# Last two attentions of an 8-core decoder: scores from float32 32-row blocks instead of stacked bfloat16 parts

## The chip, the cores and the metric

The kernel runs on all eight cores of one Trainium2 chip, one launch, one batch element per core, with no communication between cores. The metric is device time in microseconds (us) of the slowest core. Engines: TensorE (PE, with its weight loads as PEld), VectorE (DVE), ScalarE (ACT), GpSimd (POOL), SyncE (SP, which only issues DMAs here). SBUF is the on-chip memory of 128 partitions, PSUM the matmul result memory, here used as banks of 512 float32 per partition.

## The reference, cut to what matters

A decoder of two layers on x [8, 256, 128], a layernorm after every step. The change touches the second layer's two attentions. "d" is self-attention with leaky ReLU on its projections and 64 value columns a head, "e" is causal cross-attention over a context:

```python
# d: 16 heads of 8 (q, k) and 64 (v) columns, T = 256
cp = leaky_relu(x @ Wc.T + bc); q, k, v = split(cp)
attn = softmax(einsum('bqhd,bkhd->bhqk', q, k) / sqrt(8))
x = layernorm(x + x + leaky_relu(einsum('bhqk,bkhd->bqhd', attn, v) @ Wo.T + bo))
# e: 16 heads of 8 columns, 256 queries, 256 keys of the context, causal
Q, K, V = x @ Wq.T + bq, ctx @ Wk.T + bk, ctx @ Wv.T + bv
attn = softmax(where(causal, einsum('bhqd,bhkd->bhqk', Q, K) / sqrt(8), -inf))
x = layernorm(x + einsum(attn, V) @ Wo.T + bo)
# f: x = layernorm(x + bitlinear(relu(bitlinear(x, w_fc) + gate * low_rank)**2, w_proj))
```

## The kernel before

`decoder` (L1959) runs, one after another, `mixers` (first layer's attentions, all eight batches), `moe` (L192, stage "c"), `attention` for "d" and for "e" (L1540), and `ffn_layer` (L1886). Each is a `Block`: five instruction streams written out by hand, ordered by semaphores, with a barrier of all engines between stages. Nothing is planned by a program in d, e and f. `Held.load` (L132) issues the loads of all weights of d, e and f on SP near the start of moe (L267).

In `attention` PE turns x (L1750), ACT copies it out, PE projects q (and in d k) and ACT adds the bias (L1640). To get float32-like scores from bfloat16 matmuls, DVE splits q and k into three bfloat16 parts each (`split_parts`, L1385), SP writes them to DRAM (L1605), waits, and reads them back as stacks of 48 rows a head pair (`load_stack`, L1356): six DMAs for q and six for k. Half of the heads lie in partitions 0 to 63, half in 64 to 127, so that two score matmuls with 48 rows can stand beside each other on PE. For e the keys come from the context and not from x; `ContextKeys` (L1393) projects, splits and stacks them while d runs.

The softmax goes over the scores twice. First by query ("maxima", L1769): eight units of 128 queries and four heads, 1024 PSUM columns each, two buffers; DVE reduces each to four maxima (L1705). PE turns the maxima (L1791), ACT negates them into `nmT` (L1645), SP writes them as a 49th row of the q stack (L1615). Then by key (`by_key`, L1800): four head groups g, two key tiles each, scores with the maximum already subtracted by row 49; ACT takes the exponential (L1663). `outputs` (L1822) multiplies by the values in float32, four heads beside each other as 32-column blocks of PE, and in d collects the sums of the exponentials (L1838); ACT copies the result out (`keep`, L1665). In e a bfloat16 matmul with the identity adds the causal mask to each unit (L1786, L1818). PE goes `by_key(g+1)`, then `outputs(g)`.

Between these stand tasks for later: the four value projections of d (L1759) with their bias and leaky ReLU on DVE (`zv`, `V`, L1690 and L1692), the ternary weights of f (`FfnWeights.ternary`, L1496, then `turn`, L1528, one half in d and one in e), and the context's keys and values (`project`, L1420). In d, DVE does the values and the ternary weights while the stacks are on their way.

Of the kernel before, what the change touches and what calls it, by code (L numbers as in the profile page):

```python
# [17 lines left out]

F32 = mybir.dt.float32
BF16 = mybir.dt.bfloat16  # L20
I32 = mybir.dt.int32
ALU = mybir.AluOpType
# [60 lines left out]
class Held:  # L83


    def __init__(self, nc, ctx, w, name, tags):
# [4 lines left out]
        for tag in tags:  # L91
# [9 lines left out]
            if tag in ("d", "e"):  # L101
                self.add(tag, f"{tag}_bq", [P, 1])
                self.add(tag, f"{tag}_bk", [P, 1])
                self.add(tag, f"{tag}_bv", [P, 1024 if wide else P], spread=True)
# [23 lines left out]

    def __getitem__(self, name):
        return self.tiles[name]  # L130

    def load(self, eng, *tags):  # L132

        for tag in tags:
            for dst, src in self.loads[tag]:
                eng.dma_start(dst[:], src).then_inc(self.full[tag], 16)
# [1219 lines left out]
def load_stack(sp, src, dst, which, full):  # L1356

    for half in range(2):
        half_rows = slice(HALF * half, HALF * half + HALF)
        for at, n, part in BLOCKS:
            rows = slice(HALF * half + at * HD, HALF * half + (at + n) * HD)
            if which == "q":
                block = src[part, half_rows].rearrange("(d h) n -> d (h n)", d=HD).unsqueeze(0)\
                    .broadcast_to([n, HD, PAIRS * S])
            else:
                block = src[0:n, half_rows].rearrange("c (d h) n -> c d (h n)", d=HD)
            sp.dma_start(dst[rows].rearrange("p h n -> p (h n)"), block).then_inc(full, 16)  # L1370

STACK_IN = 16 * 2 * len(BLOCKS)
ONES_IN = 16 * 2


def ones_rows(sp, w, kst, full):

    for half in range(2):  # L1380
        row = HALF * half + STACK
        sp.dma_start(kst[row:row + 1], w["ones_row"]).then_inc(full, 16)


def split_parts(dve, link, src, rest, parts, done):  # L1385

    link(dve.tensor_copy(parts(0), src))
    link(dve.tensor_tensor(rest, src, parts(0), ALU.subtract))
    link(dve.tensor_copy(parts(1), rest))
    dve.tensor_tensor(parts(2), rest, parts(1), ALU.subtract).then_inc(done, 1)  # L1390


class ContextKeys:  # L1393


    def __init__(self, nc, ctx, w, held):
        sc = self.sc = Scope(nc, ctx, "ctx_keys")
        self.w, self.held = w, held
        self.ctxT = sc.sb("ctxT", [P, S])
        self.z, self.rest = sc.sb("z", [P, S]), sc.sb("rest", [P, S])  # L1400
        self.parts = sc.sb("parts", [P, PARTS, S], BF16)
        self.kst = sc.sb("kst", [P, PAIRS, S], BF16)
        self.V = sc.sb("V", [P, TT, H, 32])
        self.dram = nc.dram_tensor("ctx_keys_dram", (PARTS, P, S), BF16).ap()
        (self.ctx_in, self.cleared, self.k_full, self.z_done, self.v_full, self.v_done, self.chain, self.parts_done,
         self.parts_out, self.stack_in) = (sc.sem(n) for n in (
             "ctx_in", "cleared", "k_full", "z_done", "v_full", "v_done", "chain", "parts_done", "parts_out",
             "stack_in"))

    def load(self, sp):  # L1410
        sp.dma_start(self.ctxT[:], self.w["ctxT"][0]).then_inc(self.ctx_in, 16)
        ones_rows(sp, self.w, self.kst, self.stack_in)
# [7 lines left out]
    def project(self, pe, k_bank, v_bank):  # L1420
        self.held.wait(pe, "e")
        pe.wait_ge(self.ctx_in, 16)
        pe.matmul(k_bank[:, 0:S], self.held["e_wk"][:, :], self.ctxT[:, :], start=True, stop=True)\
# [6 lines left out]
    def keep(self, act, k_bank):  # L1430
# [3 lines left out]
            .then_inc(self.z_done, 1)  # L1434

    def split(self, dve, v_bank):
        ch = Chain(dve, self.chain)
        dve.wait_ge(self.z_done, 1)
        split_parts(dve, ch.link, self.z[:, :], self.rest[:, :], lambda c: self.parts[:, c, :], self.parts_done)
# [7 lines left out]

    def stack(self, sp):
        sp.wait_ge(self.parts_done, 1)
        sp.dma_start(self.dram.rearrange("c p n -> p c n"), self.parts[:]).then_inc(self.parts_out, 16)  # L1450
        sp.wait_ge(self.parts_out, 16)
        load_stack(sp, self.dram, self.kst, "k", self.stack_in)

    def wait_banks_free(self, eng):

        eng.wait_ge(self.z_done, 1)
        eng.wait_ge(self.v_done, TT)


class FfnWeights:  # L1460
# [20 lines left out]
    def low_rank(self, pe, bank):  # L1481
# [3 lines left out]
            .then_inc(self.bv_full, 1)  # L1485
        pe.wait_ge(self.bv_done, 1)
# [53 lines left out]
def attention(nc, x_all, w, held, tag, ffn, context):  # L1540
# [7 lines left out]
    NV = 4 if wide else 0  # L1548
    NZ = 2 if wide else 1
    UNITS = NG * TT  # L1550
    own = slice(0, TT)
    with ExitStack() as ctx:
        sc = Scope(nc, ctx, tag)
        A = sc.ps("A", [P, 2, 512])
        Sc = sc.ps("Sc", [P, 2, 1024])
        O = sc.ps("O", [P, C, 512 // C])
        Zc = sc.ps("Zc", [P, 512])
        wq, wo, bo, bq = (held[f"{tag}_{n}"] for n in ("wq", "wo", "bo", "bq"))
# [3 lines left out]
        z, rest = sc.sb("z", [P, NZ, S]), sc.sb("rest", [P, NZ, S])  # L1562
        zl = sc.sb("zl", [P, NZ, S]) if wide else z
        parts = sc.sb("parts", [P, NZ, PARTS, S], BF16)
        dram = nc.dram_tensor(f"{tag}_parts_dram", (NZ, PARTS, P, S), BF16).ap()
        qst = sc.sb("qst", [P, PAIRS, S], BF16)
        kst = sc.sb("kst", [P, PAIRS, S], BF16) if wide else context.kst
        V = sc.sb("V", [P, TT, H, 64]) if wide else context.V
        mx, nmT = sc.sb("mx", [P, TT, H]), sc.sb("nmT", [H, S], BF16)
        E = sc.sb("E", [P, 4, GJ, S])  # L1570
# [5 lines left out]
        else:  # L1576
# [4 lines left out]
        (consts, xres_done, x_turned, xT_done, z_full, z_done, leaky_done, chain, parts_done, parts_out, stack_in,  # L1581
         v_full, v_read, v_done, max_full, max_done, row_full, nm_done, mrow, scores, exp_done, pv_done, kept, rz_done,
         head_full, head_read, on_done, turned, hT_done, out_full, ve_done, rstd_done, spare) = (
            sc.sem(n) for n in (
                "consts", "xres_done", "x_turned", "xT_done", "z_full", "z_done", "leaky_done", "chain", "parts_done",
                "parts_out", "stack_in", "v_full", "v_read", "v_done", "max_full", "max_done", "row_full", "nm_done",
                "mrow", "scores", "exp_done", "pv_done", "kept", "rz_done", "head_full", "head_read", "on_done",
                "turned", "hT_done", "out_full", "ve_done", "rstd_done", "spare"))


        v_banks = [Sc[:, 1, 0:512], Sc[:, 1, 512:1024], A[:, 1, :], Zc[:, :]]

        def n_keys(qt):

            return P if causal and qt == 0 else S

        with nc.Block() as block:

            @block.sync
            def _(sp):  # L1600
                if wide:
                    ones_rows(sp, w, kst, stack_in)
# [6 lines left out]
                if wide:  # L1609
# [459 lines left out]
```

## Time and profile before

| what | value |
|---|---|
| runs of the kernel before | 603.06, 607.86, 596.31 us; median 603.06 |
| profiled execution, slowest core (7), first to last instruction | 597.3 us |
| all eight cores of that execution | 575.5 to 597.3 us |
| PE, DVE, ACT, POOL busy (core 7) | 408.9, 353.9, 231.7, 174.8 us |

For the profiled execution the page gives the span and no separate time; the median of the runs is 5.8 us above that span. All rows in this document are of core 7, in us from the start of its span. A row of the timeline has the start, the length, engine, line, operation, output<-inputs, shapes, the count of merged instructions and in brackets the idle time before and who ended it. One float32 matmul shows as two instructions (two passes over the same columns); a bfloat16 matmul as one. `48*128` after an operation is the rows and columns of PE that it uses. PEclk 0.50 is TensorE's level of 1.2 GHz, 1.00 is 2.4 GHz.

### The profile page before, as it was taken

How to read it: one execution, taken by the hardware profiler on the slowest of the kernel's cores; microseconds unless marked ns; L12 is line 12 of the kernel's file. 1: busy time of each engine (PE TensorE's matmuls, PEld its weight loads, DVE VectorE, ACT ScalarE, POOL GpSimd, SP SyncE). 2: the span in 40 equal slices, each digit the busy share in tenths (PEclk: the TensorE clock that was granted, in tenths of full speed). 3: DMA queues.
4: the chain of work that ended last, by engine and by line, in shares of the span. 5: the costliest groups of instructions: out<-in, count | busy, mean ns of one | idle time of the engine just before them, and what ended most of it. 6: DMA issues, size and time to landing. Idle time of an engine off the chain costs nothing. (4 is left out here: it accounts for less than half of the span.)

```text
span 597.3 us, 9809 instructions; the slowest of 8 cores (575.5 to 597.3 us)
## 1 busy us (share of the span) xinstructions
PE 408.9 (68%) x3339; PEld 240.7 (40%) x3339; DVE 353.9 (59%) x1111; ACT 231.7 (39%) x467; POOL 174.8 (29%) x204
## 2 busy tenths in 40 slices
PE   5324466266987988969699499999976427833753
PEld 3112233123343434423244497787755203521222
DVE  3223286389687898957472269889863762245212
ACT  1144336144766574645366233334322003400230
POOL 1044255244233222211000159888831000000000
PEclk9756557567899899998799699999979755975587
DMA  6455566357353112111100271111110200000000
GB/s 198 90 152 151 167 170 164 107 151 259 111 143 98 61 37 69 40 54 46 37 2 1 46 214 31 41 54 36 54 45 1 57 33 27 15 14 27 1 1 9
DMA packets 43632, 45.00 MB, mean 75 GB/s; under 512 B 3636, under 2 KB 36646, under 8 KB 43200
## 3 DMA queue, kind: packets, MB, share of 16 engines
q1 hardware_dynamic: 43008, 42.19, 24.9%
q10 hardware_dynamic: 576, 2.20, 1.1%
q8 instruction: 27, 0.44, 0.3%
q14 instruction: 21, 0.17, 0.1%
HBM read 38.59 MB, written 5.70 MB: 74 GB/s over the span
## 5 line engine op out<-in xcount | busy, mean ns | idle before, releaser
L1124 DVE CUSTOM_DVE_ANT_0 m_masked_out<-m_ring,m_maskq 128x256 bf16<-128x256 f32 x256 | 90.9, 420 | 42.1 <-PE m_ring L1269 41.3
L1014 ACT ACTIVATE m_E<-m_Sc 128x1024 f32<-128x1024 f32 x64 | 62.5, 1021 | 47.4 <-PE m_Sc L1299 47.4
L421 PE MATMUL c_L<-held_c_phi,c_xT 128*128 128x128 f32 x512 | 64.3, 281 | 0.7 <-ACT c_xT L297 0.7
L421 PEld LDWEIGHTS c_L<-held_c_phi,c_xT 128*128 128x128 f32 x512 | 62.9, 197 | 3.5 <-ACT c_xT L297 1.1
L963 ACT ACTIVATE m_W<-m_W,m_bs 128x128 f32<-128x128 f32 (+1 forms) x128 | 46.5, 443 | 23.3 <-POOL m_W L900 23.3
L1269 PE MATMUL m_ring<-m_bk,m_bq 48*128 48x256 bf16 x256 | 27.5, 309 | 40.1 <-DMA m_bk<-m_b_parts 28.3
L318 ACT ACTIVATE c_E<-c_L 128x1024 f32<-128x1024 f32 x32 | 32.8, 1024 | 52.2 <-PE c_L L430 50.2
L355 DVE TENSOR_REDUCE c_M<-c_L 128x128 bf16<-128x1024 f32 x32 | 38.7, 1209 | 17.1 <-PE c_L L421 17.1
L900 POOL TENSOR_TENSOR m_W<-m_W,m_future 128x1024 f32<-128x1024 f32 x16 | 37.7, 2354 | 35.7 <-DMA m_W<-gates_g_dram 35.7
L280 POOL TENSOR_TENSOR c_half_sum<-c_E 128x512 f32<-128x512 f32 x32 | 40.5, 1266 | 17.8 <-ACT c_E L318 16.1
L1299 PE MATMUL m_Sc<-m_maskk,held_identb 128*128 128x512 bf16 x128 | 42.6, 418 | 0.0
L1312 PE MATMUL m_ring<-m_E,m_bV 128*32 128x256 f32 x512 | 35.3, 394 | 0.4 <-issue 0.4
L1269 PEld LDWEIGHTS m_ring<-m_bk,m_bq 48*128 48x128 bf16 x256 | 9.2, 100 | 60.3 <-DMA m_bk<-m_b_parts 29.7
L334 DVE RECIPROCAL c_Rz<-c_Zs 128x128 f32<-128x128 f32 x32 | 30.1, 941 | 0.0
L1296 PE MATMUL m_Sc<-m_bq,m_bk 49*128 49x256 bf16 x256 | 27.2, 292 | 4.1 <-DMA m_bq<-m_nmT 3.7
L1055 DVE SCALAR_TENSOR_TENSOR m_W<-m_Sc,m_W 128x1024 f32<-128x1024 f32 x16 | 19.5, 1220 | 17.7 <-PE m_Sc L1193 17.5
L281 POOL TENSOR_TENSOR c_half_sum<-c_half_sum 128x256 f32<-128x256 f32 x32 | 23.3, 728 | 2.5
L1193 PE MATMUL m_Sc<-m_aq,m_ak 48*128 48x128 bf16 (+1 forms) x128 | 11.9, 309 | 17.0 <-issue 16.2
L907 POOL TENSOR_TENSOR mb_rstd<-mb_ve,mb_half 128x2 f32<-128x2 f32 x8 | 5.6, 696 | 53.9 <-DVE mb_ve L164 53.9
L1124 DVE DVE_READ_ACCUMULATOR2_ANT m_mx<- 128x1 f32 x256 | 21.2, 83 | 0.0
L884 POOL TENSOR_TENSOR m_zu<-m_z,m_bparts 128x512 f32<-128x512 f32 x8 | 10.0, 1254 | 36.3 <-ACT m_bparts L989 36.3
L887 POOL TENSOR_TENSOR m_bparts<-m_zu,m_bparts 128x512 bf16<-128x512 f32 x8 | 9.3, 1159 | 37.7 <-ACT m_bparts L941 37.5
(296 smaller groups left out, 763.1 us busy)
## 6 DMA issues: line engine op xcount, KB each, us to landing
m_W<-gates_g_dram SPq DMA_DIRECT2D x8, 1024.0 KB, 7.8
m_W<-gates_g_dram SPq DMA_DIRECT2D x8, 512.0 KB, 10.2
c_We<-in_c_W SPq DMA_DIRECT2D x16, 256.0 KB, 2.9
m_b_parts<-m_bparts SPq DMA_DIRECT2D x8, 384.0 KB, 3.0
m_a_parts<-m_aparts SPq DMA_DIRECT2D x8, 192.0 KB, 4.0
m_bq<-m_b_parts SPq DMA_DIRECT2D x16, 96.0 KB
m_bk<-m_b_parts SPq DMA_DIRECT2D x16, 96.0 KB
m_xT<-in_xT SPq DMA_DIRECT2D x4, 256.0 KB, 7.0
```

The lines of the kernel that those rows point to most:

```text
L280: ch.link(pool.tensor_tensor(half_sum[:], e[:, 0:4], e[:, 4:8], ALU.add))
L318: act.activation(E[:, u % KEPT], L[:, u % RING], ACT.Exp).then_inc(exp_done, 1)
L334: dve.reciprocal(Rz[:, u % 4], Zs[:, u % 4]).then_inc(rz_done, 1)
L355: dve.tensor_reduce(M[:, u % RING], L[:, u % RING].rearrange("p b n -> p n b"), AX.X, ALU.max)
L421: mm = pe.matmul(L[:, u % RING, b, :], xT[:, b, tt * P:(tt + 1) * P], phi[:, c * P:(c + 1) * P], start=b % 4 == 0, stop=True, skip_group_c ...
L900: pool.tensor_tensor(W[b % NW][:, :, cols], W[b % NW][:, :, cols], future[:, :].unsqueeze(1).broadcast_to([P, NH, P]), ALU.add)\
L963: ins = act.activation(W[b % NW][:, h, cols], W[b % NW][:, h, cols], ACT.Exp, bias=bs[:, b % 2, kt, h:h + 1], scale=-1.0)
L1014: act.activation(E[:, (2 * g + kt) % 4, :, :], Sc[:, i, :].rearrange("p (j q) -> p j q", j=GJ), ACT.Exp, scale=SCALE).then_inc(pair_free[i ...
L1124: ins = dve.tensor_tensor_reduce(masked_out[:, i, c, :], src[:, c * S:c * S + S], maskq[:, qt, :], 1.0, -BIG, ALU.add, ALU.max, accum_out= ...
L1269: mm = pe.matmul(dst[:, c * S:(c + 1) * S], q[rows, 2 * g + c, qt * P:(qt + 1) * P], k[rows, 2 * g + c, :], start=True, stop=True)
L1299: mm = pe.matmul(Sc[:, i, 512 * half:512 * half + 512], identb[:, :], maskk[:, kt].rearrange("p c q -> p (c q)"), start=False, stop=True, ...
L1312: mm = pe.matmul(dst[32 * j:32 * j + 32, 0:S], bV[b % NB][:, kt, GJ * g + j, :], E[:, (2 * g + kt) % 4, j, :], start=kt == 0, stop=kt == 1 ...
```

## The change

The stacks, the three parts, their DRAM round trips and the row 49 go. Instead wq and wk (and their biases, now loaded by four small DMAs each) are permuted so that head 4g+j of q and k lies in the 32-row block j, at eight rows of it. For each group g a copy `kz[:, g]` of k is made that is zero outside the rows of group g (multiplied by a 0/1 column `of_group`). A score matmul then contracts the whole 32-row block j of q with the block j of `kz[:, g]` in float32. Four PSUM banks, one a block j, replace the two buffers of 1024.

- Maxima: 16 units (g, j) instead of 8, each with both query tiles: two float32 matmuls; DVE reduces 512 columns (d) or 384 (e; the third segment is folded into the second by `fold`).
- The maxima are written into a 128-row tile so that a plain transposition puts them into the row that `pick` then spreads: one bfloat16 matmul per key tile subtracts the maximum (`rows.pick`), in place of row 49. Groups 0 to 2 are turned first (after 12 units), the last group by `turn_last`, which stands behind `by_key(0)`; on ACT `keep_rows(1)` stands ahead of `exps(0)`.
- By key: for each j two key tiles; in d the loop is key tile outside, j inside; in e j is outside and the identity matmul of the causal mask follows each j. The exponential is taken per j (512 or 384 columns).
- Moved: POOL permutes wq and wk at d's start (`order_weights`), the values of d go between the groups of the maxima on PE and DVE, the ternary weights behind the maxima on DVE, their transposition (`ffn.turn`) into the loop at g = 2 on PE, and the context's projection from between the passes to behind d's `spread` matmuls.

```diff
+class HeadRows:
...
+    def order_weights(self, pool, names):
+        for name in names:
+            self.held.wait(pool, name[0])
+            for f in range(2):
+                cols = slice(HALF * f, HALF * f + HALF)
+                pool.tensor_copy(self.weights[name][:, cols].rearrange("p (c g d) -> p c g d", c=2, g=NG),
+                                 self.held[name][:, cols].rearrange("p (d g c) -> p c g d", d=HD, g=NG))\
+                    .then_inc(self.weights_done, 1)
...
+    def maxima(self, dve, scores, g, j):
+        return dve.tensor_reduce(self.mx[:, g // (NG - 1), 0:scores.shape[1], 32 * j + g], scores, AX.X, ALU.max)
...
+    def turn(self, pe, n, bank):
+        for qt in range(TT):
+            mm = pe.transpose(bank[:, qt * P:(qt + 1) * P], self.mx[:, n, qt, :], self.held["ident"][:, :])
+        return mm
+    def keep(self, act, n, bank):
+        return act.activation(self.nm[:, n, :], bank[:, 0:S], ACT.Copy, scale=-1.0)
...
-                sp.wait_ge(parts_done, 1)
-                sp.dma_start(dram.rearrange("t c p n -> p (t c) n"), parts[:].rearrange("p t c n -> p (t c) n"))\
-                    .then_inc(parts_out, 16)
-                sp.wait_ge(parts_out, 16)
-                load_stack(sp, dram[0], qst, "q", stack_in)
...
+                if wide:
+                    rows.order_weights(pool, ("d_wk", "d_wq"))
+                    rows.clear(pool)
+                    rows.order_weights(pool, ("e_wk", "e_wq"))
...
+                keep_rows(0)
+                keep_rows(1)
                 exps(0)
...
                 for u in range(UNITS):
+                    g, j = u // GJ, u % GJ
+                    if u >= GJ:
+                        pe.wait_ge(max_done, u - GJ + 1)
...
+                    for qt, (at, keys) in enumerate(BY_QUERY):
+                        mm = pe.matmul(Sc[:, j, at:at + keys], q[rows_of(j), qt * P:(qt + 1) * P], kz[rows_of(j), g, 0:keys],
+                                       start=at == 0, stop=not causal, skip_group_check=True)
                     if causal:
+                        mm = pe.matmul(diagonals(j), identb[:, :], held["causal_q"][:, :, 0, :],
+                                       start=False, stop=True, skip_group_check=True)
...
+                def score_by_key(g, j, kt):
+                    at, nq = BY_KEY[kt]
+                    nm = rows.nm[:, 0 if g < NG - 1 else 1, :]
+                    pe.matmul(Sc[:, j, at:at + nq], kz[rows_of(j), g, kt * P:(kt + 1) * P], q[rows_of(j), S - nq:S],
+                              start=at == 0, stop=False, skip_group_check=True)
+                    return pe.matmul(Sc[:, j, at:at + nq], rows.pick[rows_of(j), g, :], nm[rows_of(j), S - nq:S],
+                                     start=False, stop=not causal, skip_group_check=True)
...
                 def by_key(g):
+                    if wide:
+                        for kt in range(TT):
+                            for j in range(GJ):
+                                if kt == 0:
+                                    wait_bank(g, j)
+                                mm = score_by_key(g, j, kt)
+                                if kt == 1:
+                                    mm.then_inc(scores, 1)
+                    else:
+                        for j in range(GJ):
+                            wait_bank(g, j)
+                            for kt in range(TT):
+                                score_by_key(g, j, kt)
+                            pe.matmul(diagonals(j), identb[:, :], held["causal_k"][:, :, 0, :],
+                                      start=False, stop=True, skip_group_check=True).then_inc(scores, 1)
...
+                by_key(0)
+                turn_last()
...
                 for g in range(NG):
+                    if g == 2:
+                        pe.wait_ge(nm_done, 2)
                     if g + 1 < NG:
                         by_key(g + 1)
+                    if g == 2:
+                        ffn.turn(pe, 0 if wide else 1, A[:, 0, :])
                     outputs(g)
```

## Rows read from the trace of the kernel before

**Rows 1.** Timeline of PE, DVE and ACT: landmarks of d and e
```profile
485.49 1.03 PE L1779 MATMUL d_Sc<-d_kst,d_qst 48*128 48x256 bf16 x8 [14.74 <-DMA d_kst<-d_parts_dram]
...
500.24 3.77 ACT L1663 ACTIVATE d_E<-d_Sc 128x1024 f32<-128x1024 f32 x4 [0.95 <-PE d_Sc L1811]
...
518.13 1.77 DVE L1713 RECIPROCAL d_Rz<-d_Zc 128x128 f32<-128x128 f32 x2 [16.88 <-PE d_Zc L1838]
...
546.03 0.40 PE L1779 MATMUL e_Sc<-ctx_keys_kst,e_qst 48*128 48x128 bf16 x4 [12.52 <-DMA e_qst<-e_parts_dram]
...
560.33 0.61 PE L1811 MATMUL e_Sc<-e_qst,ctx_keys_kst 49*128 49x256 bf16 x4 [2.11 <-DMA e_qst<-e_nmT]
...
572.47 0.38 ACT L1667 ACTIVATE e_Os<-e_O 128x256 f32<-128x256 f32 x1 [0.98 <-PE e_O L1832]
```

**Rows 2.** Windows of d and e: busy us (count) by engine, PEclk, DMA share, GB/s
```profile
499.40:506.70 7.30, 6.21 (x57) 2.57 (x60) 1.76 (x6) 3.77 (x4) 0.00 (x0) 0.50 0.17 48
...
546.00:556.70 10.70, 8.06 (x48) 2.12 (x48) 7.37 (x8) 0.00 (x0) 0.00 (x0) 0.50 0.01 2
560.30:564.60 4.30, 3.93 (x24) 1.06 (x24) 0.00 (x0) 2.15 (x3) 0.00 (x0) 0.50 0.00 0
564.60:568.20 3.60, 3.60 (x33) 1.30 (x36) 0.00 (x0) 2.12 (x4) 0.00 (x0) 0.50 0.00 0
```

**Rows 3.** Timeline: the projections of d and e and their biases
```profile
462.98 1.22 PE L1753 MATMUL d_Sc<-d_xT,later_d_wq 128*128 128x256 f32 x2 [0.54 <-ACT d_xT L1637]
...
465.09 0.47 ACT L1640 ACTIVATE d_z<-d_Sc,later_d_bk 128x256 f32<-128x256 f32 x1 [0.38 <-PE d_Sc L1755]
...
533.56 0.47 ACT L1640 ACTIVATE e_z<-e_Sc,later_e_bq 128x256 f32<-128x256 f32 x1 [1.31 <-PE e_Sc L1753]
```

**Rows 4.** Groups by line and shape: busy us, mean ns | idle before
```profile
L1705 DVE TENSOR_REDUCE d_mx<-d_Sc 128x4 f32<-128x1024 f32 x8 | 9.1, 1217 | 5.0 <-PE d_Sc L1779 5.0
...
L1692 DVE SCALAR_TENSOR_TENSOR d_V<-d_zv 128x512 f32<-128x512 f32 x4 | 2.8, 692 | 0.1
L1705 DVE TENSOR_REDUCE e_mx<-e_Sc 128x4 f32<-128x512 f32 x4 | 2.7, 683 | 5.1 <-PE e_Sc L1786 5.1
...
L1663 ACT ACTIVATE e_E<-e_Sc 128x512 f32<-128x512 f32 x4 | 2.4, 592 | 0.0
```

**Rows 5.** Groups of POOL by shape; SP's timeline in moe
```profile
L282 POOL TENSOR_TENSOR c_Zs<-c_half_sum 128x128 f32<-128x128 f32 x32 | 14.7, 458 | 2.5
...
353.92 0.42 SPq L136 DMA_DIRECT2D later_f_gate<-in_f_gate  x1
365.02 6.78 SPq L265 DMA_DIRECT2D c_We<-in_c_W  x2
```

**Rows 6.** Timeline: 32-column float32 blocks, weight loads at 1.2 GHz, matmuls at 2.4 GHz
```profile
503.20 0.20 PEld L1832 LDWEIGHTS d_O<-d_E,d_V 128*32 128x32 f32 x4 [0.23 <-issue]
503.63 0.20 PEld L1832 LDWEIGHTS d_O<-d_E,d_V 128*32 128x32 f32 x4 [0.23 <-issue]
...
508.24 1.07 PE L1832 MATMUL d_O<-d_E,d_V 128*32 128x256 f32 x16 [0.18 <-ACT d_Os L1667]
...
510.97 0.61 PE L1811 MATMUL d_Sc<-d_qst,d_kst 49*128 49x256 bf16 x8
```

**Rows 7.** Timeline of PE at 2.4 GHz: stacked scores and mask in turn (e)
```profile
568.87 0.39 PE L1811 MATMUL e_Sc<-e_qst,ctx_keys_kst 49*128 49x256 bf16 x4
569.20 0.39 PE L1818 MATMUL e_Sc<-later_causal_k,held_identb 128*128 128x256 bf16 x2
569.52 0.29 PE L1811 MATMUL e_Sc<-e_qst,ctx_keys_kst 49*128 49x128 bf16 x4
569.74 0.39 PE L1818 MATMUL e_Sc<-later_causal_k,held_identb 128*128 128x256 bf16 x2
```

**Rows 8.** Windows of line 543 (64 of 128 columns): busy us (count), PEclk, DMA, GB/s
```profile
7.60:11.80 4.20, 4.19 (x10) 1.00 0.93 273
11.80:16.00 4.20, 4.20 (x21) 1.00 0.51 142
```

More of the change, by code:

```diff
@@ L1353, in _ @@
                       "b.output": output})
[L1356 to L1370, printed above, removed]
@@ L1434, in keep, with keep_values @@
             .then_inc(self.z_done, 1)
[L1436 to L1439, printed above, removed]
+        act.wait_ge(self.z_done, 1)
+        act.wait_ge(self.rows.masks_done, 1)
+        for g in range(NG):
+            act.activation(self.kz[:, g, :], self.z[:, :], ACT.Copy, scale=self.rows.of_group[:, g:g + 1])\
+                .then_inc(self.kz_done, 1)
+    def keep_values(self, dve, v_bank):
         dve.wait_ge(self.v_full, 1)
@@ L1650, in exps, with keep_rows @@
+                def keep_rows(n):
+                    act.wait_ge(row_full, n + 1)
+                    rows.keep(act, n, A[:, 1, :]).then_inc(nm_done, 1)
                 def exps(g):
-                    for kt in range(TT):
-                        if g >= 2:
-                            act.wait_ge(pv_done, g - 1)
-                        act.wait_ge(scores, TT * g + kt + 1)
+                    if g >= 2:
+                        act.wait_ge(pv_done, g - 1)
+                    for j in range(GJ):
+                        act.wait_ge(scores, GJ * g + j + 1)
@@ L1707, in _ @@
-                if wide:
-                    context.split(dve, A[:, 0, :])
+                dve.wait_ge(rows.mx_clear, 1)
+                for u in range(UNITS):
+                    g, j = u // GJ, u % GJ
+                    dve.wait_ge(max_full, u + 1)
+                    rows.maxima(dve, Sc[:, j, 0:WIDTH].rearrange("p (s k) -> p s k", k=KEYS), g, j).then_inc(max_done, 1)
+                    if causal and u in (EARLY - 1, UNITS - 1):
+                        dve.wait_ge(max_done, u + 1)
+                        rows.fold(dve, u // (UNITS - 1)).then_inc(folded, 1)
+                    if wide and j == GJ - 1:
+                        for n, nth in (((0, 0),), ((2, 1),), ((1, 2), (3, 3)), ())[g]:
+                            value(n, nth)
@@ new lines, in _ @@
+                    if wide and j == GJ - 1 and g < NG - 1:
+                        if g == 2:
+                            pe.wait_ge(v_read, 2)
+                        value((2, 1, 3)[g])
+                        if g == 0:
+                            ffn.outer(pe, A[:, 0, :])
+                if causal:
+                    pe.wait_ge(folded, 1)
+                else:
+                    pe.wait_ge(max_done, EARLY)
+                if wide:
+                    pe.wait_ge(v_read, 1)
+                rows.turn(pe, 0, A[:, 1, :]).then_inc(row_full, 1)
```

328 lines of the change are left out of this document (155 added, 173 removed).

## Prediction

> **What bounds the kernel now.** I read the view of cores first (all eight within 575 to 597 us), then the timeline of the last 135 us, which hold d, e and f, then the groups by shape and windows of single stretches. The change touches d and e only. The chain of waits reaches back no further than f, so I follow d and e in the timeline by landmarks.
>
> The landmarks [rows 1] show what is slow in them: PE stands still for 14.74 us in d and 12.52 us in e until the stacks of parts have come back from DRAM, and 2.11 us more in e for the row of maxima. In the score passes that follow, DVE's reductions (d), and PE alternating between scores and mask (e), set the pace. In d the key pass begins at 1.2 GHz and runs so to 506.7; in e the clock is 1.2 GHz from 546.0 to 568.2 [rows 2]. So there is DMA latency to win, about 30 us of it; the question is what the float32 scores cost in its place, since PE is the engine that has to pay.
>
> **Prices.** A float32 matmul is two passes. Four 32-column blocks run side by side: at 1.2 GHz four weight loads come every 0.43 us [rows 6], so one pass of 256 columns takes 0.43 us, for four blocks at once. At 2.4 GHz the 48 instructions of one `outputs` (12 such passes) fill 508.24 to 510.97, less a switch of 0.11: 2.62 us, 0.22 a pass [rows 6]. A pass of 128 columns is put at half that, 0.11 (0.21 at 1.2 GHz). Bfloat16 and switches [rows 7]: 0.33 us for two passes of 256 columns and 0.22 for two of 128, so 0.11 and 0.055 a pass, and 0.11 us are left at each change between 48-row blocks and the whole array. I carry this 0.11 to 32-row blocks; it could be nothing (rival 3). No row shows 32-row float32 blocks. One block alone must cost its two passes; four blocks cost between that (all abreast, as the column blocks) and four times that (none abreast). I take abreast in d, where neighbours lie on different blocks, since the nearest row, the column blocks in float32, shows even the second pass of one block waiting behind the first passes of the others. In e the mask matmul stands between the blocks, so nothing is abreast there, whichever end holds.
>
> **d, to the first score.** The projections of q and k stay at 462.98 to about 465.1, the second bias ends at 465.56 [rows 3]. A leaky ReLU on 256 columns (about 0.4, from 0.69 for 512 [rows 4]) makes q ready at 466.0. PE meanwhile has the small f matmul and one value projection, two passes of 512 columns, at 1.2 and then 2.4 GHz: 0.4 + 0.85 + 0.43, to 466.7. New is POOL's permutation of the weights, four copies of 64 columns from d's start, about 1.1 us before PE wants them; between nothing and the 0.46 of a 128-column addition each [rows 5] they come 0 to 0.7 late; I take 0.2. First scores at 466.9 instead of 485.5.
>
> **d, maxima.** DVE now has 16 reductions of 512 (half of 1.217, 0.61 each; those of e with 512 have 0.68 alone, which would add 1) and between them the four values, two operations of 0.69 each [rows 4]: 9.8 + 5.5 = 15.3 us. The first unit costs PE 0.96, so the maxima end at 483.2. The PE work beside it is 16 units x 4 passes x 0.22 = 14.1 with nothing abreast, three value projections 2.6, switches 0.7: 17.4 at most, about a quarter of the scores if all abreast. I take DVE; the other end adds 2.
>
> **d, first exponential.** The last block of the first key tile 0.54 (0.43 + 0.11), the second key tile abreast 0.54, `turn_last` 0.6 with its switch, `keep_rows(1)` 0.4 and handoffs 0.2 (it stands ahead of `exps(0)` on ACT): 485.4 against 500.24 [rows 1], -14.8.
>
> **d, loop.** Four exponentials of 0.59 [rows 4] hold `by_key(1)` until 487.8; its last blocks 1.1; four `outputs` 10.5; two more `by_key` 2.2; the turn of f's weights, which now stands in the loop, 1.1; eight switches 0.9; the last wait for `keep` 0.65. Last output pass at 504.3 against 518.1 [rows 1]: -13.8. The context's projection, moved behind `spread`, takes 0.9, of which about 0.5 lies beside DVE's product with the head sums: +0.4 (0 to 0.9). **d: -13.4.** The ternary weights on DVE (11 operations of at most 0.69, up to 7.6 us) now follow the maxima, until 490.8, and are wanted at 496: hidden. SP loses its work. The twelve extra bias DMAs, at 0.42 each, end the loads at 359.0 instead of 354.3, before the next load of moe at 365.0 [rows 5]: nothing.
>
> **e.** The bias ends at 534.03 [rows 3], k's copies were made in d, so the first scores come at 534.1 instead of 546.03: -11.9. A maxima block is two passes of 128, two of 256, the mask and two switches: 0.22 + 0.44 + 0.11 + 0.22 = 0.99 us at 2.4 GHz, 0.43 + 0.85 + 0.21 + 0.22 = 1.71 at 1.2; DVE's 384 columns (about 0.5) are hidden. e starts at 1.2 GHz. Where PE worked without gaps from 7.6 us on, ten matmuls of line 543 took the time that 21 took from 11.8 on [rows 8] (the column says 1.00 for both; the pitch halves), so it rose after 4.2 us, and in e it rose at 568.2 after a full 3.6 us [rows 2]. I put 5 us at 1.2 GHz: 3 blocks in 5.1, 13 in 12.9, end at 552.1 (before: 556.7). Turning the maxima, `keep_rows(0)` and handoffs 1.2: `by_key(0)` at 553.3 against 560.33. A key block is 0.44 + 0.11, 0.22 + 0.055, 0.11 and two switches 0.22: 1.155. Sixteen make 18.5, four `outputs` of six passes 0.8 each 3.2, `turn_last` to the first exponential 1.6, f's second turn 1.1, last `keep` wait 0.5: 24.9. Last output at 578.2 against 572.4: **e: +5.8.** So e gives back its DMA waits and more, because every block goes through PE alone.
>
> **Sum.** -13.4 + 5.8 = -7.6: span 589.7 for 597.3. The median of the runs is 5.8 above this span; kept, the time is 603.06 - 7.6 = 595.5, that is -1.3%. A measurement of this kernel tells about 2% (12 us) from no change, so this is within it.
>
> **Rivals.** (1) The blocks are not abreast in d. In `by_key` a float32 and a bfloat16 matmul on the same block follow each other; if PE takes them in order, only the last overlaps the next block: two passes, 0.44 a block, 3.5 a `by_key` instead of 1.1. Two in the loop +4.8, `by_key(1)` +1.2, `by_key(0)` +1.2, maxima +1: +8.2, 603.7 us. For it: no row shows two neighbours on the same block beside a third. Against: the column blocks [rows 6]. The Trainium skill, "TensorE: Matmul & The Clock Gate", Part 3, says that matmuls start and end strictly in program order and only weight loads are pulled ahead; by that rule this rival holds, and the column blocks' two passes must have been put in order block by block before they reached PE, which the trace can't tell.
>
> (2) Slower: the clock doesn't rise in e. PE there stops twice a block for a switch and uses a quarter of its rows. The maxima then take 16 x 1.71 = 27.4 instead of 18.0, a key block 0.85 + 0.21 + 0.43 + 0.11 + 0.21 + 0.22 = 2.03, so 32.5 instead of 18.5, `outputs` and turns +4: +27.4, 622.9 us, +3.3%. For it: from 560.3 to 564.6 PE alternated in just this way, 3.93 of 4.30 us busy, and stayed at 1.2 GHz [rows 2]. Against: there, of a unit pair, some 0.4 us were waits for ACT and DVE, which here are gone, passes fill 87% of a block; and line 543 rose with half of the columns. It decides once the clock stays low for more than 10 of e's blocks.
>
> (3) Faster: no switch is paid between 32-row blocks and the whole array: 64 x 0.11 = 7.0 us less, 588.5 us, -2.4%. Against: each such change in rows 7 has it.
>
> **How the numbers follow.** Forecast 0.44 (own range 591 to 600), rival 1 0.26, rival 2 0.15, rival 3 0.08, 0.07 for what I don't see, on both sides. Range 586 to 622: it leaves out rival 2's upper half and little else below. Faster by over 2% (under 591.0): rival 3, an edge of the forecast and of the unseen, 0.18. Slower (over 615.1): most of rival 2 and some unseen, 0.16. Within: 0.66.
>
> **What would show it.** First scores 4 to 5 us after d's turn of x and 3 us after e's; no DMA between the turns and the ends of d and e; d's maxima at DVE's pace, some 16 us; e's maxima some 18 us with PE rather than DVE ending the waits; four PE weight loads of d's `by_key` close together (rival 1: one after another, 0.44 apart); PEclk 1.00 in e from about 540 on (rival 2: 0.50). It is wrong if e's key pass isn't longer than before, or d's maxima take over 20 us.

## The result, and the profile after

The changed kernel is slower: 634.37 us (median of 4 runs, 633.33 to 637.85) beside 604.35 for the kernel before on the same chip (4 runs); the ratio is 1.059, 95% interval 1.047 to 1.070. Medians, here and below, are over all runs; ratios and their intervals leave out the runs of a second, slower state, in which the cores of a die run longer at a lower clock, so a ratio is not the quotient of the medians. The profiled execution (core 5, span 631.3 us) says where.

The table comes from the profiled execution of each kernel: for every core the times of the landmarks of [rows 1], and of each step the median over the eight cores, in us. It has the experiments below too. "Turn" is PE's transposition of x at the start of d, e or f, "max" the end of the last reduction, "last output" the end of d's last matmul with the values, "tail" runs from d's turn of x to the end of the span.

| kernel | d: turn to max | to first exp | to last output | d in all | e: turn to first reduction | to max | to first exp | to last exp | to f's turn | e in all | tail |
|---|---|---|---|---|---|---|---|---|---|---|---|
| before | 33.3 | 5.0 | 17.4 | 55.6 | 16.0 | 9.7 | 4.9 | 9.6 | 9.5 | 49.6 | 135.2 |
| after | 22.6 | 3.5 | 21.0 | 47.0 | 5.1 | 29.0 | 10.1 | 30.8 | 13.4 | 88.4 | 166.2 |
| d_only | 22.6 | 3.5 | 21.0 | 47.0 | 15.8 | 9.7 | 4.9 | 10.1 | 9.9 | 50.4 | 129.0 |
| e_abreast | 23.0 | 3.5 | 20.8 | 46.9 | 5.1 | 14.0 | 3.7 | 13.2 | 10.0 | 45.9 | 123.6 |
| e_grouped | 22.5 | 3.5 | 21.0 | 47.0 | 5.1 | 14.0 | 6.4 | 22.4 | 10.8 | 58.7 | 136.2 |
| e_no_mask | 22.8 | 3.5 | 20.7 | 47.1 | 4.8 | 8.8 | 6.5 | 19.0 | 12.3 | 51.5 | 129.5 |
| e_one_block | 22.7 | 3.5 | 21.0 | 47.0 | 5.0 | 22.9 | 9.1 | 26.8 | 13.2 | 77.0 | 154.9 |
| e_half_block | 22.8 | 3.5 | 20.6 | 46.8 | 5.0 | 22.9 | 9.1 | 26.8 | 13.6 | 77.4 | 155.1 |
| e_full_rows | 22.9 | 3.5 | 20.3 | 46.8 | 5.0 | 13.2 | 4.7 | 14.6 | 10.3 | 47.8 | 125.0 |
| e_full_waits | 22.5 | 3.5 | 21.0 | 47.0 | 5.0 | 38.5 | 7.4 | 14.6 | 10.3 | 75.8 | 153.3 |
| late_values_5 | 18.9 | 4.0 | 19.9 | 42.3 | 5.1 | 14.0 | 3.7 | 12.8 | 10.1 | 45.8 | 118.4 |
| mixed_5 | 18.6 | 3.6 | 21.6 | 43.9 | 5.0 | 13.2 | 2.7 | 11.0 | 10.1 | 41.9 | 117.4 |

So d won 8.6 us, and e lost 38.8; with small shifts the tail is 31.0 longer, about the whole loss. In the page's slices the change is plain: PE is busy to the end, at half the clock (rows of PE and of the granted clock):

```profile
PE   5234263577897988885995999997968986999953
...
PEclk9655667668897989978996999998978695555557
```

The same in windows of e, from its turn of x to f's (window, length, busy us and count of PE, PEld, DVE, ACT, POOL, then PEclk, DMA share, GB/s), which answer to [rows 2]:

```profile
525.56:530.65 5.09, 3.99 (x10) 2.00 (x11) 0.00 (x0) 0.86 (x2) 0.56 (x1) 0.50 0.00 0
530.65:559.61 28.96, 28.79 (x77) 15.48 (x77) 9.24 (x17) 0.14 (x1) 0.00 (x0) 0.50 0.00 1
559.61:569.67 10.06, 9.35 (x30) 5.60 (x30) 6.19 (x12) 0.53 (x3) 0.00 (x0) 0.50 0.00 0
569.67:600.48 30.81, 30.18 (x120) 17.78 (x120) 0.00 (x0) 8.29 (x19) 0.00 (x0) 0.50 0.00 1
600.48:613.92 13.44, 7.15 (x48) 4.09 (x47) 3.03 (x12) 1.75 (x4) 0.74 (x2) 0.50 0.00 1
```

The clock is 0.50 in every row, that is 1.2 GHz, though PE counts as busy for 28.79 of 28.96 us. ACT's sixteen exps fill 8 of 31 us; nothing but PE is late. One maxima block and one key block in the timeline of PE, which answer to [rows 7]:

```profile
530.12 0.39 PE L1816 MATMUL e_Sc<-later_causal_q,held_identb 128*128 128x256 bf16 x1
530.44 0.92 PEld L1812 LDWEIGHTS e_Sc<-ctx_keys_kz,e_z 32*128 32x128 f32 x4 [0.22 <-issue]
530.44 1.65 PE L1812 MATMUL e_Sc<-ctx_keys_kz,e_z 32*128 32x128 f32 x4
...
532.01 0.10 PEld L1816 LDWEIGHTS e_Sc<-later_causal_q,held_identb 128*128 128x128 bf16 x1 [0.65 <-issue]
532.02 0.39 PE L1816 MATMUL e_Sc<-later_causal_q,held_identb 128*128 128x256 bf16 x1
...
532.34 1.65 PE L1812 MATMUL e_Sc<-ctx_keys_kz,e_z 32*128 32x128 f32 x4
...
572.49 1.22 PE L1846 MATMUL e_Sc<-e_z,ctx_keys_kz 32*128 32x256 f32 x2
...
574.71 0.79 PE L1846 MATMUL e_Sc<-e_z,ctx_keys_kz 32*128 32x256 f32 x1
```

A maxima block comes every 1.90 us (530.44 to 532.34), a key block every 2.22 (572.49 to 574.71). PE's weight loads stand idle for 0.65 us before that of the mask, with no releaser but its own issue: it takes all 128 rows, the passes before it 32 of them. The Trainium skill, "TensorEngine Tiling (Array Packing)", "Key Properties", says that a change of the tiling mode drains TensorE; these rows agree.

In d, one `by_key` at 2.4 GHz in the timeline of PE, and the outputs behind it:

```profile
500.14 0.72 PE L1846 MATMUL d_Sc<-d_zl,d_kz 32*128 32x256 f32 x8
500.68 0.30 PE L1848 MATMUL d_Sc<-rows_nm,rows_pick 32*128 32x256 bf16 x4
500.79 0.62 PE L1846 MATMUL d_Sc<-d_zl,d_kz 32*128 32x256 f32 x8
501.22 0.30 PE L1848 MATMUL d_Sc<-rows_nm,rows_pick 32*128 32x256 bf16 x4
501.45 1.07 PE L1884 MATMUL d_O<-d_E,d_V 128*32 128x256 f32 x16
```

and the windows of d from the end of the maxima to the first exponential, and on to the last output:

```profile
487.46:490.94 3.48, 3.17 (x22) 1.95 (x18) 3.24 (x8) 0.28 (x1) 0.00 (x0) 0.50 0.02 5
490.94:499.50 8.56, 7.82 (x64) 5.07 (x68) 3.45 (x5) 4.13 (x9) 0.00 (x0) 0.50 0.00 0
499.50:511.95 12.45, 11.73 (x208) 6.72 (x204) 0.00 (x0) 6.41 (x12) 0.00 (x0) 1.00 0.01 3
```

The four row blocks do lie side by side (a whole `by_key` in 1.31 us), but d's key stage begins at 1.2 GHz and stays there until 499.5.

### The profile page after: what moved, and what is told of

The parts are those of the page before. It is cut to its first block and busy times, and to the rows that moved or that the text cites. A ratio compares the mean times of both kernels' runs of the same rounds, so it can differ in the third digit from the quotient of the medians.

```text
span 631.3 us, 10297 instructions; the slowest of 8 cores (614.4 to 631.3 us)
## 1 busy us (share of the span) xinstructions
PE 475.7 (75%) x3535; PEld 287.5 (46%) x3535; DVE 354.3 (56%) x1122; ACT 237.0 (38%) x491; POOL 178.1 (28%) x214
## 3 DMA queue, kind: packets, MB, share of 16 engines
q1 hardware_dynamic: 40864, 39.80, 22.7%
## 5 line engine op out<-in xcount | busy, mean ns | idle before, releaser
L1023 ACT ACTIVATE m_E<-m_Sc 128x1024 f32<-128x1024 f32 x64 | 62.6, 1021 | 46.8 <-PE m_Sc L1308 46.8
L1278 PE MATMUL m_ring<-m_bk,m_bq 48*128 48x256 bf16 x256 | 27.4, 310 | 39.8 <-DMA m_bk<-m_b_parts 29.8
L1321 PE MATMUL m_ring<-m_E,m_bV 128*32 128x256 f32 x512 | 37.7, 416 | 0.4 <-issue 0.4
L1846 PE MATMUL e_Sc<-e_z,ctx_keys_kz 32*128 32x256 f32 (+1 forms) x64 | 29.5, 562 | 1.5 <-ACT e_E L1677 0.9
L1812 PE MATMUL e_Sc<-ctx_keys_kz,e_z 32*128 32x128 f32 (+1 forms) x64 | 26.3, 563 | 0.6 <-ACT e_z L1657 0.6
L1409 DVE TENSOR_REDUCE rows_mx<-e_Sc 128x3 f32<-128x384 f32 x16 | 9.0, 559 | 26.2 <-PE e_Sc L1816 26.2
```

Source lines behind the costliest of these rows:

```text
L1023: act.activation(E[:, (2 * g + kt) % 4, :, :], Sc[:, i, :].rearrange("p (j q) -> p j q", j=GJ), ACT.Exp, scale=SCALE).then_inc(pair_free[i ...
L1278: mm = pe.matmul(dst[:, c * S:(c + 1) * S], q[rows, 2 * g + c, qt * P:(qt + 1) * P], k[rows, 2 * g + c, :], start=True, stop=True)
L1321: mm = pe.matmul(dst[32 * j:32 * j + 32, 0:S], bV[b % NB][:, kt, GJ * g + j, :], E[:, (2 * g + kt) % 4, j, :], start=kt == 0, stop=kt == 1 ...
```

## The experiments

All in e unless said otherwise; d of the changed kernel stands in each.

**d_only.** d as changed, e and its stacks as before; SP sends the context's stack behind the context's projection.

```diff
-            attention(nc, x_all, w, later, "e", weights, context, rows)
+            attention_by_stacks(nc, x_all, w, later, "e", weights, context)
```

> Only the wide attention d has the new scores; e is the attention of before with its stacks, and its key stack leaves SP behind d's last output. If the loss lies in e alone, this run has d's gain alone: by the stages of the two traces d won about 8.5 us, so about 596 us (ratio 0.986). By the prediction's own d term (-13.4) it would be 591. Rival: d's new end (context projection behind the wide attention instead of beside it) delays e's key stack; then e's first scores come later than 15 us after its turn, and the time stays at 600 to 604.

Measured: 595.03 us beside 604.99, ratio 0.993 (0.986 to 1.000). The table gives d the same 47.0 us, e's first scores are not delayed, and the tail is 6.2 us shorter. The loss lies in e alone. The interval reaches 1.000, so d's gain is read from the tail, not from the time.

**e_abreast.** The same instructions in another order: the scores of four heads, tile by tile over the row blocks, then their four masks.

```diff
-                        for j in range(GJ):
-                            wait_bank(g, j)
-                            for kt in range(TT):
-                                score_by_key(g, j, kt)
+                        for kt in range(TT):
+                            for j in range(GJ):
+                                if kt == 0:
+                                    wait_bank(g, j)
+                                score_by_key(g, j, kt)
+                        for j in range(GJ):
                             pe.matmul(diagonals(j), identb[:, :], held["causal_k"][:, :, 0, :],
...
+                        for qt, (at, keys) in enumerate(BY_QUERY):
+                            for j in range(GJ):
...
+                        for j in range(GJ):
+                            pe.matmul(diagonals(j), identb[:, :], held["causal_q"][:, :, 0, :],
```

> The changed kernel, with e's instructions in another order only: for each four heads all score matmuls first (a query or key tile at a time over the four row blocks), then the four causal masks. Theory A (one block at a time: each mask over the whole array closes the way to its neighbour, so blocks never lie side by side and TensorE idles at each switch): the maxima fall from 1.90 us a block to 13 us or less for all sixteen, the key stage from 2.2 us a block to about 1.1, e gets 30 us or more shorter, near 600 us, and the clock may rise. Theory B (only the low clock, which 32-row work can't lift, makes e long): the order changes little at 1.2 GHz, saving under 8 us, and the clock stays at 0.5 through e.

Measured: 585.93 us, ratio to before 0.983 (0.972 to 0.995): faster than both kernels, by order alone, though by less than 2% against the one before. Four heads of maxima in the timeline of PE:

```profile
532.77 2.94 PE L1809 MATMUL e_Sc<-ctx_keys_kz,e_z 32*128 32x128 f32 x16 [0.21 <-DVE rows_mx L1409]
535.64 0.56 PEld L1812 LDWEIGHTS e_Sc<-later_causal_q,held_identb 128*128 128x128 bf16 x4 [0.65 <-issue]
535.64 1.03 PE L1812 MATMUL e_Sc<-later_causal_q,held_identb 128*128 128x256 bf16 x4
```

one `by_key`, still at 1.2 GHz:

```profile
555.77 1.25 PE L1861 MATMUL e_Sc<-e_z,ctx_keys_kz 32*128 32x256 f32 x8
...
557.69 0.59 PE L1890 MATMUL e_Sc<-later_causal_k,held_identb 128*128 128x256 bf16 x2
```

and its windows of the maxima and of the loop:

```profile
532.07:546.05 13.98, 13.00 (x68) 8.89 (x68) 8.09 (x17) 0.38 (x1) 0.00 (x0) 0.50 0.00 1
...
549.78:562.94 13.16, 12.33 (x136) 8.45 (x136) 2.73 (x4) 7.21 (x20) 0.00 (x0) 0.68 0.01 2
```

Sixteen passes take 2.94 us where four took 1.65, the 0.65 us stands once for four masks, and e is 42.5 us shorter. The maxima still ran at 1.2 GHz; the clock rose only within the loop. So theory A has the direction and the size (it said 30 us or more), but the new order alone did not lift the clock in the maxima, whose sixteen took 14.0 us for the 13 it allowed.

**e_grouped.** Only the masks grouped; a row block's matmuls stay together (the cut is against e_abreast).

```diff
-                        for qt, (at, keys) in enumerate(BY_QUERY):
-                            for j in range(GJ):
+                        for j in range(GJ):
+                            for qt, (at, keys) in enumerate(BY_QUERY):
```

> e_abreast with only the masks grouped: the score and pick matmuls keep the changed kernel's order (a row block's matmuls one behind the other, then the next row block), and the four masks follow. If it is enough that masks don't stand between neighbours, neighbouring row blocks overlap in pairs: the maxima stay near the 14 us of e_abreast (VectorE and the masks bound them there), the key stage takes 14 to 16 us for 13.2, the time 586 to 590. If all four row blocks must be fed in turn, a block costs what e_one_block's did, 1.4 us in the maxima, and the time is above 605.

Measured: 607.76 and 597.34 us, both above the 586 to 590 expected. The maxima are those of e_abreast (14.0), as expected; the key stage was not: 22.4 us, not 14 to 16. Its loop, and two blocks of it:

```profile
545.05:567.47 22.42, 21.79 (x124) 13.66 (x128) 0.22 (x1) 7.31 (x20) 0.00 (x0) 0.50 0.00 1
547.69 1.22 PE L1861 MATMUL e_Sc<-e_z,ctx_keys_kz 32*128 32x256 f32 x4
...
548.71 1.22 PE L1861 MATMUL e_Sc<-e_z,ctx_keys_kz 32*128 32x256 f32 x4
```

There four matmuls on one block stand in a row, so only the ends of neighbours overlap: at 1.2 GHz a block comes every 1.02 us (547.69 to 548.71), where e_abreast takes 1.92 for four (555.77 to 557.69), and the clock stays at 0.50 through the loop. Of the 42.5 us that e_abreast took off e, grouping the masks gives 29.7, going round the row blocks the other 12.8, and part of that is the higher clock in e_abreast's loop (0.68).

**e_no_mask.** The masks go (the cut shows the first of two), the order stays block by block.

```diff
-                        mm = pe.matmul(diagonals(j), identb[:, :], held["causal_q"][:, :, 0, :],
-                                       start=False, stop=True, skip_group_check=True)
```

> The changed kernel with e's causal mask matmuls left out (its scores are then those of all keys within the computed tiles); order block by block as in the changed kernel. Theory A: with the masks gone neighbouring blocks run side by side as d's do, the maxima take under 1 us a block, and the time falls by 30 us or more, to about 600. Theory B: the clock stays at 0.5, only the masks' own 0.33 us and their switches go, about 32 x 0.4 = 13 us, 621.

Measured: 593.91 us (one run). With the masks go 37 of e's 88.4 us, not theory B's 13, so theory A has the time. The clock stays where theory B put it, as the window of the loop shows:

```profile
543.60:562.60 19.00, 18.33 (x107) 11.93 (x108) 0.09 (x1) 8.25 (x19) 0.00 (x0) 0.50 0.00 1
```

**The four that separate rows from stops.** e_one_block puts every score, pick and mask matmul of e on rows 0 to 31, so that no change of rows is left; it leaves out the heads of the other rows.

```diff
-            return slice(32 * j, 32 * j + 32)
+            return slice(32 * j, 32 * j + 32) if wide else slice(0, 32)
...
-                        mm = pe.matmul(diagonals(j), identb[:, :], held["causal_q"][:, :, 0, :],
+                        mm = pe.matmul(diagonals(j), identb[0:32, :], held["causal_q"][0:32, :, 0, :],
```

> The changed kernel with every score, pick and mask matmul of e on the same rows 0 to 31 (so all sixteen heads are taken from block 0, and the mask is its first 32 keys): the count, columns and order of the matmuls are unchanged, but nothing ever goes from 32 rows to 128, so TensorE streams 32-row work without a stop. Theory R (a quarter of the rows in work is what keeps the clock low): the clock stays at 0.5 through the maxima and the key stage although there are no gaps; a block falls only by its switches, from 1.81 us to about 1.5, and the key block from 2.2 to about 1.85; about 620 us. Theory G (the stops at each change from 32 rows to 128 keep it low): the clock rises some us into the maxima, a block comes to about 0.8 us, and e is over 30 us shorter, 590 to 600 us.

e_full_rows multiplies over all 128 rows, with k masked to one head at a time (sixteen copies, and a pick table for each).

```diff
-        for g in range(NG):
-            act.activation(self.kz[:, g, :], self.z[:, :], ACT.Copy, scale=self.rows.of_group[:, g:g + 1])\
+        for u in range(H):
+            h = GJ * (u % GJ) + u // GJ
+            act.activation(self.kz[:, h, :], self.z[:, :], ACT.Copy, scale=self.rows.of_head[:, h:h + 1])\
...
-            return slice(32 * j, 32 * j + 32)
+            return slice(32 * j, 32 * j + 32) if wide else slice(0, P)
```

> The changed kernel with e's score and maximum matmuls over all 128 rows: sixteen copies of k masked to one head each (sixteen ScalarE copies, about 7 us, beside d's end) and sixteen pick tables, so no block of 32 rows is left in e's scores; order and masks as in the changed kernel. If the quarter of the rows keeps the clock low (theory B), the clock now rises within e's maxima, a block takes about 0.9 us, the key stage about 1.1 us a block, and e is 30 us or more shorter (600 us or below). If the waits at the masks keep it low (theory A) and they come from the change between 32 rows and 128, they go too, and the same is seen; if they don't, the block stays at 1.7 us or more at clock 0.5, and the time at 625 to 635.

e_full_waits adds to it a stop at each maxima block; e_half_block instead cuts e_full_rows to rows 0 to 63, and so leaves out the heads of the other half.

```diff
+                    if causal and u:
+                        pe.wait_ge(max_done, u)
```

> The kernel e_full_rows (scores of e over all 128 rows) with one wait more: in the maxima TensorE starts a block only when VectorE has reduced the block before, so that it stands idle for some 0.8 us in each. Theory R: the clock still rises within e's maxima, as in e_full_rows (there 0.90 by 533 to 538 us), and a block takes about 0.75 + 0.85 = 1.6 us. Theory G: with more idle time a block than the changed kernel had (0.3 to 0.65 us), the clock stays at 0.5 through the maxima, and a block takes about 1.5 + 0.85 = 2.3 us.

> e_full_rows with every score, pick and mask matmul of e cut to rows 0 to 63 (so the eight heads of rows 64 to 127 have scores of zero, and the mask is its first 64 keys): half of the array's rows, one block at a time, no change of rows. On 32 rows in this form (e_one_block) the clock stayed at 0.5 and a maxima block took 1.43 us; on 128 (e_full_rows) it rose about 5 us into the maxima. If the clock goes by how much of the array is at work, and half is enough: as e_full_rows, maxima 13.2 us, about 594. If half is too little: as e_one_block, maxima 22.9 us at 0.5, about 620.

Measured, in windows of the maxima (for e_full_waits also the two stages behind them). e_one_block, 621.4 us (one run):

```profile
529.54:552.40 22.86, 22.86 (x77) 16.49 (x75) 9.24 (x17) 0.00 (x0) 0.00 (x0) 0.50 0.00 1
```

e_half_block, 614.23 us (one run):

```profile
522.61:545.47 22.86, 22.86 (x77) 16.56 (x75) 9.23 (x17) 0.00 (x0) 0.00 (x0) 0.50 0.00 1
```

e_full_rows, 594.52 us, ratio 0.997 (0.988 to 1.006):

```profile
531.67:544.87 13.20, 12.82 (x77) 10.05 (x75) 9.14 (x17) 0.34 (x1) 0.00 (x0) 0.91 0.00 1
```

e_full_waits, 622.14 us (one run):

```profile
533.18:571.68 38.50, 28.04 (x77) 16.65 (x77) 9.23 (x17) 0.13 (x1) 0.00 (x0) 0.50 0.00 0
571.68:578.68 7.00, 6.29 (x30) 4.83 (x30) 6.19 (x13) 0.53 (x2) 0.00 (x0) 0.66 0.00 0
578.68:593.31 14.63, 14.00 (x126) 10.86 (x130) 0.00 (x0) 8.30 (x20) 0.00 (x0) 1.00 0.01 2
```

The counts and columns are the same, and PE is busy without a gap in the first two, all but without in the third. On 32 rows the clock stays at 0.50, and on 64 likewise, to the hundredth of the time; on 128 it rises within the maxima. And on 128 rows with a stop in each block it stays at 0.50 too, until the maxima, and with them the waits, are over. All eight cores of each run show the same. So neither theory holds alone: theory R foresaw e_one_block (1.5 us a block, 621 us), and e_half_block came out as its "half is too little"; theory G foresaw e_full_waits (its 2.3 us a block was 2.5). One block at a time, the clock rose only where all the rows were at work and nothing stopped PE; the changed e had neither. Zeros among the data do not explain it: the masked k has eight rows that are not zero in e_one_block as in e_full_rows.

Three things stay open. The stop of e_full_waits costs about 1.0 us a block, the two switches of the changed e 0.4, so these runs do not show whether such short stops alone would hold the clock down on 128 rows. Between 64 and 128 rows nothing was tried. And in half of the blocks of e_half_block all of k is zero, which no run separates from the rows.

The blocks show the prices, in the timeline of PE; e_one_block at 1.2 GHz:

```profile
532.18 1.48 PE L1812 MATMUL e_Sc<-ctx_keys_kz,e_z 32*128 32x128 f32 x4
...
533.04 0.15 PEld L1816 LDWEIGHTS e_Sc<-later_causal_q,held_identb 32*128 32x128 bf16 x1
...
533.68 1.48 PE L1812 MATMUL e_Sc<-ctx_keys_kz,e_z 32*128 32x128 f32 x4
```

and e_full_rows at 2.4:

```profile
538.75 0.82 PE L1826 MATMUL e_Sc<-ctx_keys_kz,e_z 128*128 128x128 f32 x4
...
539.51 0.82 PE L1826 MATMUL e_Sc<-ctx_keys_kz,e_z 128*128 128x128 f32 x4
```

A maxima block without switches is 1.50 us at 1.2 GHz and 0.76 at 2.4; with its two switches, at 1.2, it was 1.90, so a switch costs 0.20 there. The load for the mask, on the same 32 rows, no longer waits.

**late_values** (twice). e_abreast, and in d three of DVE's four value tiles stand behind the sixteen maxima; PE's last value projection goes behind `turn_last`.

```diff
-                        for n, nth in (((0, 0),), ((2, 1),), ((1, 2), (3, 3)), ())[g]:
+                        for n, nth in (((0, 0),), (), (), ((2, 1), (1, 2), (3, 3)))[g]:
```

> e_abreast, and in d three of VectorE's four value tiles (the add and the leaky step of 0.68 us each) behind the sixteen maxima instead of between them. If d's maxima are bound by VectorE (theory: 16 x 0.62 us of reductions and 8 x 0.69 of values make up 15.0 us), d's first exp comes 4.1 us sooner and the values are hidden under the first exps: about 582 us, where e_abreast gave 586, and the clock falls later or not at all at d's key stage. Rival: TensorE's 16-pass groups at 0.5 clock (2.7 us per four) take the bound over, and the gain stays under 2 us; or the value tiles are late for the first outputs and give it back.

> The kernel late_values once more with more rounds: its tail was 119.1 us from d's turn to the end, 16 us shorter than that of the kernel before (135.2). So a ratio of about 0.973.

Measured: 587.64 us (5 runs, ratio to before 0.986, 0.974 to 0.997) and 589.28 (12 runs, 0.984, 0.977 to 0.991). d's maxima do end 4 us sooner, so DVE was their bound, and the tail is 5.2 us shorter than e_abreast's; but neither ratio is below e_abreast's 0.983, so the times don't show the expected gain. What the trace adds is two cores of one execution whose clock differs in d. Core 3, from max to first exp and on to the last output:

```profile
472.65:474.75 2.10, 2.10 (x28) 1.47 (x25) 2.03 (x4) 0.28 (x1) 0.00 (x0) 1.00 0.04 8
474.75:492.67 17.92, 15.70 (x266) 9.00 (x268) 8.63 (x15) 10.54 (x21) 0.00 (x0) 1.00 0.01 2
```

and core 0:

```profile
475.86:479.42 3.56, 3.56 (x27) 2.75 (x28) 2.58 (x4) 0.28 (x1) 0.00 (x0) 0.50 0.00 0
479.42:501.12 21.70, 19.47 (x266) 10.05 (x268) 8.09 (x14) 10.54 (x21) 0.00 (x0) 0.79 0.01 2
```

The same instructions take 20.0 us at 2.4 GHz and 25.3 where the clock is 1.2 for the first part.

**mixed** (twice). late_values, with e's maxima over 128 rows as in e_full_rows and its key stage side by side as in e_abreast.

```diff
+                        part = rows_of(j) if wide else slice(0, P)
+                        keep = kz[part, g, 0:keys] if wide else context.kh[:, GJ * j + g, 0:keys]
```

> late_values with e's maxima over all 128 rows (sixteen masked copies of k) and its key stage side by side in 32-row blocks. Theory R: the full-row maxima lift the clock as in e_full_rows (13.2 us for the sixteen), and the key stage then runs at 2.4 GHz side by side, bound by ScalarE's sixteen exps of 0.50 us: first exp to last exp about 10 us where e_abreast took 13.2; together 3 us less than late_values, about 579. Theory G says the same if the clock is held by the streaming of the side-by-side blocks; if 32-row work lets the clock fall again within some us, the key stage takes 13 us and nothing is gained.

> The kernel mixed once more with more rounds: tail 117.7 us, 17.5 us shorter than before's, ratio about 0.971; against late_values 1.4 us, less than can be told.

Measured: 586.54 us (4 runs) and 582.27 (6 runs), the latter with a ratio to before of 0.977 (0.968 to 0.986): the lowest of the study, though late_values lies within its interval. e's windows, maxima, to the first exp, loop:

```profile
522.93:536.07 13.14, 12.76 (x77) 10.05 (x75) 9.13 (x17) 0.34 (x1) 0.00 (x0) 0.92 0.01 1
536.07:538.76 2.69, 2.19 (x30) 1.79 (x30) 2.48 (x7) 0.32 (x2) 0.00 (x0) 1.00 0.00 0
538.76:549.73 10.97, 10.13 (x136) 7.44 (x136) 3.71 (x6) 7.12 (x20) 0.00 (x0) 1.00 0.01 2
```

Full-row maxima raise the clock, and four 32-row blocks side by side then keep it at 1.00, on all eight cores of this execution. In the execution profiled for the first measurement the loop ran at 1.00 on six cores and at 0.86 on two, so that it is kept is not certain.

## Why the prediction was wrong, step by step

**The step that failed** is the one in e: "I put 5 us at 1.2 GHz: 3 blocks in 5.1, 13 in 12.9". All sixteen maxima blocks and all sixteen key blocks ran at 1.2 GHz. Rival 2 is what happened, with chance 0.15. Of the two reasons given for it, a quarter of the rows is enough by itself, one block at a time (e_one_block); the stops at the switches cost time, but whether they alone would hold the clock down is not shown. What was set against it did not carry over. That the waits for ACT and DVE would be gone was no help: the maxima of e_one_block have no stop at all. And line 543 rose with half of the array's columns [rows 8]; half of its rows, in e_half_block, did not do.

**The loss divided.** e went from 49.6 to 88.4 us, +38.8. Taking away the switches (after to e_one_block) gives 11.4 back; going from 32 rows to 128 without stops (e_one_block to e_full_rows) 29.2, by the clock; e_full_rows is 1.8 below before. So, taken in this order, the clock is three quarters of the loss and the switches the rest. The shares hold for work of one block at a time: e_abreast got as much back (e in 45.9) with the clock still low in the maxima, by letting blocks share the time.

**Rival 2's size** was short: +27.4 for it made 622.9. Two terms were mis-sized. A switch costs 0.20 us in e, not the 0.11 carried over from [rows 7]: a maxima block is 1.90 for 1.71, a key block 2.22 for 2.03, together 32 x 0.19 = 6.1 us. The clock is not the whole difference, for the stacks of the kernel before paid 0.11 at 1.2 GHz too:

```profile
546.36 0.61 PE L1786 MATMUL e_Sc<-later_causal_q,held_identb 128*128 128x256 bf16 x2
546.90 0.61 PE L1779 MATMUL e_Sc<-ctx_keys_kst,e_qst 48*128 48x256 bf16 x4
547.44 0.61 PE L1786 MATMUL e_Sc<-later_causal_q,held_identb 128*128 128x256 bf16 x2
```

From 546.36 to 547.44 are 1.08 us; four passes of 0.21 leave about 0.23 for two switches. So what failed is the carrying over from bfloat16 blocks of 48 rows to float32 blocks of 32; whether the type or the rows make the difference was not tried. The other term is d, 4.8 short: 622.9 + 6.1 + 4.8 = 633.8. That this lies within 0.6 us of the measured time is partly luck: the span grew by 34.0 us, 2.9 of them ahead of d, while the median lies 3.1 us above the span where the prediction kept 5.8.

**d**: -8.6 us, not -13.4. The maxima end 22.6 us after the turn, where the prediction's 483.2 made 21.2 (the first score came after 5.5 for 4.9, the first reduction 2.1 behind it for 0.96). To the first exponential it took 3.5 for 2.2, and from there to the last output 21.0 for 18.9. These last two were priced at 2.4 GHz, and the clock was 1.2 until 499.5. Core 3 of late_values, at 2.4 throughout, has 2.1 and 17.9, with one value projection more: the prices were about right, the clock was not. Why it falls near the end of d's maxima was not tried; the trace shows beside it that PE stood still there, waiting for DVE:

```profile
485.76 1.34 PE L1846 MATMUL d_Sc<-d_zl,d_kz 32*128 32x256 f32 x3 [1.80 <-DVE rows_mx L1409]
```

A slip without effect: twelve loads of 0.42 us end at 359.4, not 359.0, still ahead of 365.0.

**What held.** e's first score 2.98 us after its turn (528.54 after 525.56), 3.0 predicted; the DMA latency is gone from both. DVE bound d's maxima, 15.0 us from the first reduction for 15.3. The price without switches: 0.76 a maxima block at 2.4 GHz, which the terms 0.22, 0.44 and 0.11 made 0.77. Four blocks abreast in d: 1.31 us a `by_key`, where 1.1 was put and rival 1 said 3.5. The rule behind rival 1 (program order, the Trainium skill, "TensorE: Matmul & The Clock Gate", Part 3) is not what the recorded starts show: the program puts each block's pick right behind its scores, and the trace starts the first passes of all four blocks, their second passes, then the four picks (500.14 and 500.68 above). Whether PE or what feeds it put them in this order, the trace does not tell. Rival 3 (no switch cost) is refuted by the 0.20.

## What to carry to other kernels

Price a new PE stage at both clocks, and ask first which of them it will get: "PE is busy" doesn't say, since a stage of 32-row matmuls, one block at a time, was busy for 22.86 of 22.86 us at 1.2 GHz. When small row blocks replace stacked ones, the order of issue is part of the change: go round all row blocks before returning to the first, and put whole-array matmuls behind the group, not between; here that alone turned +5.9% into -1.7%. And where one operand can be masked with zeros, a contraction over all rows costs no more passes; here the maxima ran at 0.91 of the full clock where the 32 rows had 0.50, though sixteen masked copies and block-by-block order left the whole level with the kernel before (0.997).

## What the runs showed of the hardware that was not expected

- Work on half of the rows, one block at a time, left TensorE at 1.2 GHz through maxima that kept PE busy for 22.86 of 22.86 us, and through the key stage behind them (e_half_block); half of the columns had let it rise [rows 8].
- A change between float32 blocks of 32 rows and the whole array costs 0.20 us at 1.2 GHz; between the bfloat16 blocks of 48 rows of the kernel before and the whole array it costs 0.11 at either clock.
- Two cores running the same program in one execution differed in the clock of d's key stage, and by 5.2 us for it (core 3 and core 0 of late_values).
